# Preln attention and quantised dense stage on eight cores: values decayed and summed by single groups, chunk 4 transposed behind values 3, output bias added ahead of the dense stage

## The chip, the cores and the metric

The kernel runs on the 8 cores of one Trainium2 chip. Each core runs the same program on its own data. The metric is the device time in microseconds (us) of the slowest core. The time before is 367.07 us, the median of 3 runs (366.97 to 367.76).

## The reference, cut to what matters

```python
def step(kv, inp):                      # linear attention with decay, one scan over the sequence
    qi, ki, vi = inp
    scores = einsum('bhid,bhjd->bhij', qi, ki) * diag
    o_intra = einsum('bhij,bhje->bhie', scores, vi)
    o_inter = einsum('bhid,bhde->bhie', qi * q_dec, kv)
    kv = blk * kv + einsum('bhjd,bhje->bhde', ki * k_dec, vi)
    return kv, o_intra + o_inter

x = x + attention(layernorm(x), wq, wk, wv, wo)        # x: 2 x 2048 x 512, 16 heads of 128, 4 k/v groups
x = x + ffn(layernorm(x), ...)
# ffn: relu(x @ w_up + b_up + x @ a @ b) @ w_down + b_down + ... ; 4-bit weights with a scale for 64 rows,
# both products with a low-rank term (rank 16)
```

Queries and keys are rotated by position, and each of the 16 heads has its own decay rate. A head with a fast decay forgets all but the last chunks, one with a slow decay (group 3 above all) remembers all of them.

## The kernel before, in words

Each core owns 512 rows of the output (4 chunks of 128 rows) of one of the two sequences. It computes keys and values of all 16 chunks of its window of 2048 rows. Chunks 0 to 11 are the prefix; they only feed the sums of decayed key-value products. Chunks 12 to 15 are the core's own. Products are done in three matmuls of single-pass fp32r, each operand split into a high and a low part (`split_product`, lines 194 to 196).

Each engine has a list of its work in a fixed, hand-written order, with semaphores between the engines. For prefix chunk n the work is:

- TensorE (PE): `keys(n)` (12 matmuls into `bank_k`), `transpose_x(n+1)` (L623), `values(n)` (12 matmuls into `bank_v`), `state_sums(n-1)` (into `bank_st`). `keys(n+1)` waits for the low part of the transposed chunk n+1.
- VectorE (DVE): `rotate_keys(n)` (L990 to L992), `low_decayed(n-1, u)` (L1005), `low_of_transposed` of chunk n+1 (L966), `low_keys(n)` (L1000), every second chunk `statistics` (L913, L916) for later chunks.
- ScalarE (ACT): `high_decayed` (L1294), `high_of_transposed` (L1272), `copy_values` (L1287), `high_keys` (L1277), `normalize` (L1250).
- GpSimd (POOL): `add_keys(n)` (L1501), then `decay_values(n, u)` (L1519, one operation a group), for some chunks `norm_scale` (L1489 to L1495) or `low_weight` (L1482).

The decayed values of a chunk live in the two tiles `vd[0]` (groups 2 and 3) and `vd[1]` (groups 0 and 1). There is one copy of each, so the decay of chunk n may write a tile only when the sums of chunk n-1 have read it. Groups 2 and 3 are decayed, split and summed as one unit: one count of `vd_ready`, `vd_hi_ready`, `vd_lo_ready` and `sum_ready` for both. Ahead of `add_keys(n)`, for n from 3 to 12, POOL waits until DVE has made the low part of this unit:

```python
if 2 < n <= PRE_CHUNKS:
    pool.wait_ge(vd_lo_ready, 2 * (n - 1) + 1)
add_keys(n)
```

After the prefix the kernel does the own chunks, the queries, 16 steps (t = 0 to 15) of scores, outputs and output projection, and then the dense stage. In the dense stage a weight piece i is loaded into one of 4 stage tiles and its scales into the ring of weights. Pieces 0 to 5 are centred on ACT and scaled on POOL (L1547), the later ones scaled on DVE (L1083). DVE then adds the low-rank product from `bank_lora` (`whole_weight`, L1087), ACT makes the high part (L1259), POOL the low part (L1482). The bias `b_down` is loaded over the low parts of the own values (`v_own`) and added to the residual by POOL (`residual`, L1557) during the steps with down pieces 1, 3, 5 and 7. The load of piece i waits until stage tile i-4 has been read, and the DMA issues of SyncE (SP) stand in a fixed order too.

## Time and profile before

| | |
|---|---|
| median of 3 runs | 367.07 us |
| the profiled execution | 367.93 us |
| its span on the slowest core (core 0) | 366.1 us |
| spans of the 8 cores | 364.5 to 366.1 us |
| PE busy | 353.5 us (97%) |
| DVE, ACT, POOL busy | 269.0, 187.2, 252.9 us |
| granted TensorE clock, mean of a core | 0.990 to 0.992 |

The span is the time from the first to the last instruction of a core; the profiled execution's own time is 1.8 us longer than its span. Busy times are of the whole span, so what an engine costs must be read from the stretch in which it is waited for.

### The profile page before, as it was taken

The page shows a single profiled execution, that of the slowest core. Times are in us where ns is not written, and L with a number is a line of the kernel's source. Part 1 is how long each engine was busy: PE and PEld are TensorE (multiplying, and loading weights), DVE is VectorE, ACT ScalarE, POOL GpSimd, SP SyncE. Part 2 cuts the span into 40 slices and gives each one's busy share as a digit, 9 for nine tenths or more (in the row PEclk, how much of TensorE's full clock was granted, in tenths as well). Part 3 has the DMA queues.
Part 4 walks back from the last instruction along what each step waited for, and adds up shares of the span by engine and source line. Part 5 has one row for each costly group of instructions (what it writes and reads, how often), then busy time and mean ns, then how long its engine had stood idle before and what let it go on. Part 6 is the DMA issues. An engine that isn't in the chain of part 4 may idle for free.

```text
span 366.1 us, 5190 instructions; the slowest of 8 cores (364.5 to 366.1 us)
## 1 busy us (share of the span) xinstructions
PE 353.5 (97%) x1744; PEld 298.5 (82%) x1744; DVE 269.0 (73%) x450; ACT 187.2 (51%) x320; POOL 252.9 (69%) x206
## 2 busy tenths in 40 slices
PE   7898999999999999999999999999999999999995
PEld 5687888888778878888888888888898888888884
DVE  5888768877879993987566466536969997889812
ACT  4555646556567866867545564454655324231310
POOL 1456867788888874966643765564368999999950
PEclk9999999999999999989999999999999999999999
DMA  7994000001000440742053434499537899798503
GB/s 178 288 326 150 2 2 0 0 2 57 2 1 0 81 121 0 195 152 65 23 144 88 115 57 88 135 184 210 105 74 155 186 246 180 188 157 196 59 0 115
DMA packets 23641, 39.60 MB, mean 108 GB/s; under 512 B 3136, under 2 KB 5952, under 8 KB 23616
## 3 DMA queue, kind: packets, MB, share of 16 engines
q1 hardware_dynamic: 23616, 39.28, 45.2%
q8 instruction: 14, 0.23, 0.3%
q14 instruction: 11, 0.09, 0.1%
HBM read 38.22 MB, written 1.05 MB: 107 GB/s over the span
## 4 chain that ended last, share of the span: by engine, by line
PE 80%; DVE 7%; POOL 5%; issue 2%; DMA 2%; ACT 2%; SPq 1%; DVEq 0%; POOLq 0%
PE bank_st L194 13%; PE bank_st L196 13%; PE bank_st L195 13%; PE bank_tr L719 4%; PE bank_k L194 4%; PE bank_k L196 4%; PE bank_k L195 4%; PE bank_v L196 3%; PE bank_v L194 3%; PE bank_v L195 3%; PE bank_tr L194 3%; PE bank_tr L195 3%; PE bank_tr L196 3%; POOL arena L1519 2%; DMA arena<-in_x 2%
## 5 line engine op out<-in xcount | busy, mean ns | idle before, releaser
L1482 POOL TENSOR_TENSOR w_ring_r<-w_ring,w_ring_r 128x512 fp32r<-128x512 f32 (+1 forms) x67 | 91.1, 1373 | 39.4 <-ACT w_ring_r L1259 39.0
L1519 POOL TENSOR_TENSOR arena<-arena,k_decay 128x512 f32<-128x512 f32 (+3 forms) x52 | 54.4, 1072 | 11.3 <-PE bank_st L196 10.5
L1259 ACT CAST w_ring_r<-w_ring 128x512 fp32r<-128x512 f32 (+1 forms) x71 | 41.9, 607 | 39.1 <-DVE w_ring L1087 36.9
L1083 DVE SCALAR_TENSOR_TENSOR w_ring<-arena,w_ring 128x512 f32<-128x512 int32 x26 | 36.1, 1389 | 0.0
L1294 ACT CAST arena_r<-arena 128x1024 fp32r<-128x1024 f32 (+6 forms) x30 | 25.7, 869 | 17.8 <-POOL arena L1519 17.8
L194 PE MATMUL bank_st<-xt_own_r,w_ring_r 128*128 128x512 f32 (+1 forms) x96 | 34.5, 359 | 0.0
L195 PE MATMUL bank_st<-xt_own_r,w_ring_r 128*128 128x512 f32 (+1 forms) x96 | 34.2, 356 | 0.0
L196 PE MATMUL bank_st<-xt_own_r,w_ring_r 128*128 128x512 f32 (+1 forms) x96 | 34.1, 356 | 0.0
L1005 DVE TENSOR_TENSOR arena_r<-arena,arena_r 128x1024 fp32r<-128x1024 f32 (+6 forms) x30 | 32.8, 1118 | 0.8 <-ACT arena_r L1294 0.7
L1501 POOL TENSOR_TENSOR arena<-arena,rot 128x384 f32<-128x384 f32 (+1 forms) x16 | 22.6, 1415 | 13.2 <-DVE arena_r L1005 12.7
L1533 POOL TENSOR_TENSOR rot<-rot,arena 128x512 f32<-128x512 f32 x16 | 20.7, 1295 | 13.9 <-ACT rot L1311 13.9
L1552 POOL TENSOR_TENSOR kt_own_r<-kt_own,kt_own_r 128x512 fp32r<-128x512 f32 x16 | 25.1, 1572 | 3.7 <-DVE kt_own_r L1098 3.6
L1060 DVE TENSOR_TENSOR bank_tr<-bank_tr,arena 128x512 f32<-128x512 f32 x16 | 11.2, 697 | 22.3 <-PE bank_tr L196 22.3
L194 PE MATMUL bank_st<-w_ring_r,arena_r 128*128 128x512 f32 (+1 forms) x68 | 26.5, 389 | 0.0
L196 PE MATMUL bank_st<-w_ring_r,arena_r 128*128 128x512 f32 (+1 forms) x68 | 26.3, 386 | 0.0
L195 PE MATMUL bank_st<-w_ring_r,arena_r 128*128 128x512 f32 (+1 forms) x68 | 26.2, 386 | 0.0
L1539 POOL TENSOR_TENSOR states_r<-states,states_r 16x512 fp32r<-16x512 f32 x10 | 13.6, 1365 | 17.3 <-ACT states_r L1335 16.9
L194 PE MATMUL bank_st<-arena_r 128*128 128x512 f32 (+3 forms) x52 | 20.4, 392 | 3.4 <-DVE arena_r L1005 1.8
L1098 DVE CAST kt_own_r<-kt_own 128x512 fp32r<-128x512 f32 x16 | 13.2, 826 | 13.9 <-ACT kt_own L1361 13.9
L1000 DVE TENSOR_TENSOR arena_r<-arena,arena_r 128x384 fp32r<-128x384 f32 (+1 forms) x15 | 14.3, 951 | 10.4 <-ACT arena_r L1277 10.4
L194 PEld LDWEIGHTS bank_st<-xt_own_r,w_ring_r 128*128 128x128 f32 x96 | 18.2, 190 | 2.9 <-issue 0.3
L196 PEld LDWEIGHTS bank_st<-xt_own_r,w_ring_r 128*128 128x128 f32 x96 | 18.2, 190 | 2.5
(175 smaller groups left out, 1016.0 us busy)
## 6 DMA issues: line engine op xcount, KB each, us to landing
w_ring<-in_w_attn SPq DMA_DIRECT2D x32, 256.0 KB, 4.5
arena<-in_w_ffn SPq DMA_DIRECT2D x32, 256.0 KB, 5.5
w_ring<-in_w_scale SPq DMA_DIRECT2D x64, 128.0 KB, 5.5
arena<-in_x SPq DMA_DIRECT2D x5, 512.0 KB, 9.3
states<-in_lora SPq DMA_DIRECT2D x10, 256.0 KB, 4.5
w_ring<-in_w_attn SPq DMA_DIRECT2D x8, 192.0 KB, 6.4
x_own<-in_x SPq DMA_DIRECT2D x2, 512.0 KB, 10.0
arena<-in_c_q_decay SPq DMA_DIRECT2D x4, 256.0 KB, 5.1
```

The lines of the kernel that those rows point to most:

```text
L194: pe.matmul(out, ll, rh, start=first, stop=False, **how)
L195: pe.matmul(out, lh, rl, start=False, stop=False, **how)
L196: return pe.matmul(out, lh, rh, start=False, stop=last, **how)
L1005: dve.tensor_tensor(lo, full, hi.bitcast(F32), ALU.subtract).then_inc(vd_lo_ready, 1)
L1083: dve.scalar_tensor_tensor(w_full(p), stage[u % STAGES].bitcast(I32), CENTER, w_full(p), ALU.subtract, ALU.mult)\
L1259: act.copy(w_hi(p)[:, cols], w_full(p)[:, cols]).then_inc(w_hi_ready, 1)
L1294: act.copy(hi, full).then_inc(vd_hi_ready, 1)
L1482: pool.tensor_tensor(lo, full, hi.bitcast(F32), ALU.subtract).then_inc(w_lo_pool, 1)
L1501: pool.tensor_tensor(k, k, rot_b(n)[:, c0:W], ALU.add).then_inc(k_added, 1)
L1519: ins = pool.tensor_tensor(dst[:, heads, :], v, dec, ALU.mult)
L1533: pool.tensor_tensor(rot_b(hh), rot_b(hh), sin, ALU.mult).then_inc(q_rotated, 1)
L1552: pool.tensor_tensor(lo, full, hi.bitcast(F32), ALU.subtract).then_inc(h_lo_ready, 1)
```

## The change: what it does, and the diff

1. **Units.** In the prefix the values are decayed, split and summed in three units, group 2, group 3, and groups 0 and 1 together (`PREFIX_UNITS`), each with its own count. The own chunks keep two. POOL's wait ahead of `add_keys` goes.
2. **Order in the prefix.** `values(2)` and `values(3)` come ahead of the transposes of chunks 3 and 4. DVE makes the low parts of groups 2 and 3 ahead of `rotate_keys(n)` and the low part of the keys last in an iteration. The x chunks 2 and 3 are loaded, normalised and counted singly; chunk 3 is scaled by POOL. `norm_scale(4)` of POOL stands between the decays of groups 2 and 3 of chunk 2.
3. **Front.** Low parts of weight pieces 3 and 6 move from POOL to DVE, those of 4 and 5 from DVE to POOL. Pieces 6 and 7 are loaded ahead of the rotation tables, whose first part now has two chunks. The four query weights that were split in chunks 7 to 10 are split in chunks 4 to 7.
4. **Dense stage.** `b_down` is loaded ahead of piece 8 instead of piece 12. POOL adds it to the residual behind the low parts of pieces 0, 3 and 4 and in the step of down piece 1. DVE scales each weight two pieces ahead of its `whole_weight`.

```diff
-LN_GROUPS = ((0,), (1,)) + tuple((n, n + 1) for n in range(2, CHUNKS, 2)) + ...
+LN_GROUPS = ((0,), (1,), (2,), (3,)) + tuple((n, n + 1) for n in range(4, CHUNKS, 2)) + ...
-LN_ON_POOL = (3, 4, 5)
+LN_ON_POOL = (3, 4, 5, 6)
+PREFIX_UNITS = ((2,), (3,), (0, 1))
+SCALE_AHEAD = 2
-    LOW_ON_DVE = (0, 1, 4, 5, 7)
+    LOW_ON_DVE = (0, 1, 3, 6, 7)
@@ SyncE, dense stage
         for i in range(FFN_AHEAD, len(FFN_PIECES)):
+            if i == FFN_AHEAD + 2:
+                sp.wait_ge(ob_ready, TASKS)
+                sp.dma_start(b_down, dram["b_down"][0:1, :].partition_broadcast(P)).then_inc(b_down_loaded, 16)
             load_piece(FFN_FIRST + i)
-            if i == 12:
-                sp.wait_ge(ob_ready, TASKS)
-                sp.dma_start(b_down, ...).then_inc(b_down_loaded, 16)
@@ TensorE
-        state_sums(0, (1,))
+        state_sums(0, HALVES[1])
+        values(2)
         transpose_x(3)
-        values(2)
         state_sums(1)
         for n in range(3, CHUNKS):
             keys(n)
+            if n == 3:
+                values(n)
             if n + 1 < CHUNKS:
                 transpose_x(n + 1)
-            values(n)
+            if n > 3:
+                values(n)
@@ GpSimd, prefix
-        for n in range(2, CHUNKS):
-            if 2 < n <= PRE_CHUNKS:
-                pool.wait_ge(vd_lo_ready, 2 * (n - 1) + 1)
+        add_keys(2)
+        decay_values(2, 0)
+        norm_scale(4)
+        decay_values(2, 1)
+        decay_values(2, 2)
+        for n in range(3, CHUNKS):
             add_keys(n)
...
-            if 7 <= n < 11:
-                low_weight(2 * KT + n - 7)
+            if 4 <= n < 8:
+                low_weight(2 * KT + n - 4)
@@ GpSimd, dense stage
         for i in range(FFN_AHEAD - 1):
+            if i == 1:
+                residual(0)
             if i == STAGES:
                 scale_weight(4)
                 scale_weight(5)
+                residual(1)
             low_weight(FFN_FIRST + i)
+        residual(2)
...
-            if side == "down" and m in (1, 3, 5, 7):
-                residual(m // 2)
+            if side == "down" and m == 1:
+                residual(3)
@@ VectorE, dense stage
+        for i in range(POOL_TILES, FFN_AHEAD + SCALE_AHEAD):
+            scale_weight(i)
         for i, (side, m) in enumerate(STEPS):
             if side == "up":
                 high_hidden(m)
             if i + FFN_AHEAD < len(FFN_PIECES):
                 whole_weight(i + FFN_AHEAD)
+            if i + FFN_AHEAD + SCALE_AHEAD < len(FFN_PIECES):
+                scale_weight(i + FFN_AHEAD + SCALE_AHEAD)
```

POOL in chunks 2 and 3, before. L1519 is the decay of one group (512 columns for groups 2 and 3, fewer for group 1), L1489 to L1495 the normalisation, L1501 the addition of the rotated keys.

```order
L1501 TENSOR_TENSOR arena<-arena,rot 128x384 [waits k_rotated]
L1519 TENSOR_TENSOR arena<-arena,k_decay 128x512 [waits sum_ready,v_copied]
L1519 TENSOR_TENSOR arena<-arena,k_decay 128x512
L1519 TENSOR_TENSOR arena<-arena,k_decay 128x256 [waits sum_ready,v_copied]
L1501 TENSOR_TENSOR arena<-arena,rot 128x384 [waits k_rotated,vd_lo_ready]
```

The same stretch of POOL now (L1552 is the addition, L1571 the decay, L1540 to L1546 the normalisation of chunks 4 and 5).

```order
L1552 TENSOR_TENSOR arena<-arena,rot 128x384 [waits k_rotated]
L1571 TENSOR_TENSOR arena<-arena,k_decay 128x512 [waits sum_ready,v_copied]
L1540 TENSOR_TENSOR ln_ve<-ln_mv,ln_eps 128x2 [waits ln_chain]
L1542 TENSOR_TENSOR ln_rstd<-ln_ve,ln_power 128x2 [waits ln_ve_pool]
L1544 TENSOR_TENSOR ln_t_83<-ln_mv,ln_rstd 128x2 [waits ln_rstd_pool]
L1546 TENSOR_TENSOR ln_nmr<-ln_zero,ln_t_83 128x2 [waits ln_mr_pool]
L1571 TENSOR_TENSOR arena<-arena,k_decay 128x512 [waits sum_ready,v_copied]
L1571 TENSOR_TENSOR arena<-arena,k_decay 128x256 [waits sum_ready,v_copied]
L1552 TENSOR_TENSOR arena<-arena,rot 128x384 [waits k_rotated]
```

The second group has a wait of its own, the normalisation stands between the two groups, and the wait for `vd_lo_ready` is gone from the addition.

POOL at the start of the dense stage, now (L1533 low part of a weight, L1609 the bias onto the residual, L1599 the scaling of pieces 4 and 5, L1604 the low part of the hidden tile).

```order
L1533 TENSOR_TENSOR w_ring_r<-w_ring,w_ring_r 128x512 [waits w_hi_ready]
L1609 TENSOR_TENSOR x_own<-x_own,v_own 128x512 [waits b_down_loaded,xn_ready]
L1533 TENSOR_TENSOR w_ring_r<-w_ring,w_ring_r 128x512 [waits w_hi_ready] x3
L1599 TENSOR_TENSOR w_ring<-arena,w_ring 128x512 [waits w_loaded2,stage_centered]
L1599 TENSOR_TENSOR w_ring<-arena,w_ring 128x512 [waits w_loaded3,stage_centered]
L1609 TENSOR_TENSOR x_own<-x_own,v_own 128x512 [waits b_down_loaded,xn_ready]
L1533 TENSOR_TENSOR w_ring_r<-w_ring,w_ring_r 128x512 [waits w_hi_ready]
L1609 TENSOR_TENSOR x_own<-x_own,v_own 128x512 [waits b_down_loaded,xn_ready]
L1604 TENSOR_TENSOR kt_own_r<-kt_own,kt_own_r 128x512 [waits h_hi_ready]
```

Before, the first four rows of L1533 (L1482 there) followed each other and none of the three additions of the bias stood here: the first now waits for the load of the bias ahead of the low part of piece 1.

## Rows read from the trace of the kernel before

**Rows 1.** Page, busy time of PE in the whole span.
```profile
PE 353.5 (97%) x1744; PEld 298.5 (82%) x1744; DVE 269.0 (73%) x450; ACT 187.2 (51%) x320; POOL 252.9 (69%) x206
```

**Rows 2.** Waits of PE, whole span: total us, times, longest.
```profile
PE bank_st L194 <- DVE arena_r L1005: 1.8, 4, 0.9
PE bank_v L194 <- DVE w_ring_r L955: 1.5, 1, 1.5
PE bank_st L194 <- DVE arena_r L1000: 1.3, 1, 1.3
```

**Rows 3.** Timeline of PE, end of values 2 and sums 1: start, us, instruction.
```profile
28.05 0.34 PE L196 MATMUL bank_v<-w_ring_r,arena_r 128*128 128x384 f32 x1
29.65 0.50 PE L194 MATMUL bank_st<-arena_r 128*128 128x512 f32 x1 [1.26 <-DVE arena_r L1000]
```

**Rows 4.** Timeline of PE: keys 4 begin, sums 3 and sums 6 wait.
```profile
37.97 0.34 PE L194 MATMUL bank_k<-w_ring_r,arena_r 128*128 128x384 f32 x1
43.63 0.47 PE L194 MATMUL bank_st<-arena_r 128*128 128x512 f32 x1 [0.87 <-DVE arena_r L1005]
...
64.37 0.47 PE L194 MATMUL bank_st<-arena_r 128*128 128x512 f32 x1 [0.40 <-DVE arena_r L1005]
```

**Rows 5.** Timeline of POOL: decays of chunk 2, a normalisation, addition of keys.
```profile
31.46 2.78 POOL L1519 TENSOR_TENSOR arena<-arena,k_decay 128x512 f32<-128x512 f32 x3 [0.83 <-PE bank_st L196]
...
41.80 0.19 POOL L1489 TENSOR_TENSOR ln_ve<-ln_mv,ln_eps 128x2 f32<-128x2 f32 x1
...
43.84 1.02 POOL L1501 TENSOR_TENSOR arena<-arena,rot 128x384 f32<-128x384 f32 x1
```

**Rows 6.** Timeline of DVE: low keys alone and beside POOL, transposed, statistics.
```profile
31.20 0.56 DVE L1000 TENSOR_TENSOR arena_r<-arena,arena_r 128x384 fp32r<-128x384 f32 x1 [0.43 <-ACT arena_r L1277]
...
43.75 0.68 DVE L966 TENSOR_TENSOR arena_r<-bank_tr,arena_r 128x512 fp32r<-128x512 f32 x1
...
46.78 1.27 DVE L913 BATCH_NORM_STATS2 ln_stats<-arena 128x6 f32<-128x512 f32 x2
...
66.15 1.44 DVE L1000 TENSOR_TENSOR arena_r<-arena,arena_r 128x384 fp32r<-128x384 f32 x1 [0.86 <-ACT arena_r L1277]
```

**Rows 7.** Timeline of ACT: high parts of a transposed chunk and of keys.
```profile
42.18 0.58 ACT L1272 CAST arena_r<-bank_tr 128x512 fp32r<-128x512 f32 x1
...
44.89 0.51 ACT L1277 CAST arena_r<-arena 128x384 fp32r<-128x384 f32 x1 [1.61 <-POOL arena L1501]
```

**Rows 8.** Windows: stretch, length, PE, PEld, DVE, ACT, POOL busy, PEclk, DMA share, GB/s.
```profile
45.45:100.35 54.90, 53.93 (x270) 45.82 (x269) 44.20 (x85) 30.51 (x50) 43.49 (x40) 1.00 0.04 10
151.00:166.00 15.00, 15.00 (x67) 12.83 (x66) 12.55 (x21) 9.85 (x18) 10.40 (x9) 0.81 0.59 172
260.00:261.00 1.00, 1.00 (x6) 0.84 (x5) 0.88 (x5) 0.00 (x0) 0.00 (x0) 1.00 0.97 96
```

**Rows 9.** Timeline of PE: last output of attention, first up product, low-rank product 9.
```profile
258.09 0.40 PE L736 MATMUL bank_tr<-arena_r,v_own_r 128*128 128x512 f32 x1
...
265.24 0.36 PE L194 MATMUL bank_st<-xt_own_r,w_ring_r 128*128 128x256 f32 x1
...
280.07 0.35 PE L769 MATMUL bank_v<-states_r 128*128 128x256 f32 x1 [0.82 <-DVE w_ring L1087]
```

**Rows 10.** Timeline of POOL: low part of piece 1, one addition of the bias.
```profile
262.67 1.29 POOL L1482 TENSOR_TENSOR w_ring_r<-w_ring,w_ring_r 128x512 fp32r<-128x512 f32 x1 [2.69 <-ACT w_ring_r L1259]
...
297.60 1.62 POOL L1557 TENSOR_TENSOR x_own<-x_own,v_own 128x512 f32<-128x512 f32 x1
```

**Rows 11.** Timeline of DVE, first hidden tile; groups by line, scaling of weights.
```profile
275.04 0.43 DVE L1098 CAST kt_own_r<-kt_own 128x512 fp32r<-128x512 f32 x1 [1.97 <-ACT kt_own L1361]
...
L1083 DVE SCALAR_TENSOR_TENSOR w_ring<-arena,w_ring 128x512 f32<-128x512 int32 x26 | 36.1, 1389 | 0.0
```

**Rows 12.** Page, DMA issues: count, KB each, us from issue to landing.
```profile
arena<-in_c_cos SPq DMA_DIRECT2D x1, 256.0 KB, 2.7
...
v_own<-in_b_down SPq DMA_DIRECT2D x1, 256.0 KB, 6.3
```

More of the change, by code:

```diff
@@ L459, in program, with units, unit_of, units_until @@
         for w, j in ((w_ring_r, 0), (w_ring_r, 1), (w_ring, 1)))
-    def live_vd(n, u):
-        return DH * next(h for h in range(2 * GROUP) if h % GROUP >= first_live[n][HALVES[u][h // GROUP]])
+    def units(n):
+        return PREFIX_UNITS if n < PRE_CHUNKS else HALVES
+    def unit_of(n, g):
+        return next(i for i, unit in enumerate(units(n)) if g in unit)
+    def units_until(n, i=-1):
+        return sum(len(units(m)) for m in range(n)) + range(len(units(n)))[i] + 1
+    def unit_vd(n, i):
+        unit = units(n)[i]
+        live = [(g % 2 * GROUP + first_live[n][g]) * DH for g in unit if first_live[n][g] < GROUP]
+        return vd[0 if unit[0] in HALVES[0] else 1], slice(live[0], (unit[-1] % 2 + 1) * W)
     def q_slot(hh):
@@ L540, in load_tok_tables @@
         def load_tok_tables(i):
-            chunks = slice(0, 4) if i == 0 else slice(4, CHUNKS)
+            chunks = slice(0, 2) if i == 0 else slice(2, CHUNKS)
             cols = slice(chunks.start * HALF, chunks.stop * HALF)
@@ L568, in _ @@
         sp.dma_start(b_up, dram["b_up"]).then_inc(ffn_tables_loaded, 16)
-        for i in range(5, ln_group_of(PRE_CHUNKS)):
+        for i in range(6, ln_group_of(PRE_CHUNKS)):
             load_x(i)
@@ L843, in _ @@
         transpose_x(2)
[L844 removed]
+        state_sums(0, HALVES[0])
         keys(2)
[L846 removed]
+        state_sums(0, HALVES[1])
+        values(2)
         transpose_x(3)
[L848 removed]
         state_sums(1)
@@ L1123, in _ @@
         low_decayed(0, 0)
+        low_decayed(0, 1)
         low_of_transposed(("x", 2))
+        low_decayed(0, 2)
+        statistics(3)
         rotate_keys(1)
-        low_decayed(0, 1)
-        statistics(3)
+        low_decayed(1, 0)
+        low_decayed(1, 1)
+        low_keys(1)
         rotate_keys(2)
-        low_decayed(1, 0)
-        low_keys(1)
+        low_decayed(1, 2)
         low_of_transposed(("x", 3))
-        low_decayed(1, 1)
+        statistics(4)
         low_keys(2)
-        statistics(4)
-        for n in range(3, PRE_CHUNKS + 1):
-            rotate_keys(n)
-            for u in range(2):
-                low_decayed(n - 1, u)
+        low_decayed(2, 0)
+        rotate_keys(3)
+        low_decayed(2, 1)
+        low_decayed(2, 2)
+        low_keys(3)
+        low_of_transposed(("x", 4))
+        dve.wait_ge(late_hi_ready, 1)
+        dve.tensor_tensor(late_lo, late_full, late_hi.bitcast(F32), ALU.subtract).then_inc(late_lo_ready, 1)
+        statistics(5)
+        for n in range(4, PRE_CHUNKS + 1):
+            if n == PRE_CHUNKS:
+                rotate_keys(n)
+            low_decayed(n - 1, 0)
+            low_decayed(n - 1, 1)
+            if n < PRE_CHUNKS:
+                rotate_keys(n)
+            low_decayed(n - 1, 2)
             low_of_transposed(("x", n + 1))
@@ L1289, in copy_values, with high_decayed @@
                 act.copy(v_own_hi[:, n - PRE_CHUNKS, :], bank_v[:, :]).then_inc(v_hi_ready, 1)
-        def high_decayed(n, u):
-            act.wait_ge(vd_ready, 2 * n + u + 1)
-            hi, _, full = (t[:, live_vd(n, u):2 * W] for t in vd[u])
+        def high_decayed(n, i):
+            act.wait_ge(vd_ready, units_until(n, i))
+            tile, cols = unit_vd(n, i)
+            hi, _, full = (t[:, cols] for t in tile)
             act.copy(hi, full).then_inc(vd_hi_ready, 1)
```

135 lines of the change are left out of this document (73 added, 62 removed).

## The prediction

> **What bounds the kernel now.** I read the page first. PE is busy for 353.5 of 366.1 us [rows 1], so only what PE waits for can be won, and anything that PE newly waits for is lost. Hence the second view, the waits of PE [rows 2]. In the prefix PE waits once for the low part of the keys (1.3 us, ahead of sums 1), four times for the low part of the decayed values (1.8 us together, ahead of sums 3, 4, 5 or 6), and once at the front for the low part of a value weight (1.5 us). The reader is to see that these waits are few and short, that all end on DVE, and that all but the front one stand at the start of a `state_sums`.
>
> The third view, the timeline of PE, gives the true price of a wait. A matmul with 384 columns is shown 0.34 us long [rows 3], and in a full pipeline the next starts about 0.17 us after it. Between the last matmul of values 2 at 28.05 and the first of sums 1 at 29.65 lie 1.60 us, so this wait costs 1.60 - 0.17 = 1.43 us and not 1.26. The pipeline adds some 0.16 us to each wait. The five waits of the prefix thus cost 1.3 + 1.8 + 5 x 0.16 = 3.9 us. In the dense stage one wait stands out, 0.82 us for `whole_weight(7)` at 280.07 [rows 9], with the pipeline 1.0 us. So 4.9 us, 1.3% of the time, is the most that the change can win beside the front.
>
> **The change part by part: prefix.** No matmul is added or removed, and the count of columns is the same. What moves is when PE may go on.
>
> *Front.* The low part of piece 4 no longer stands on DVE behind the normalisation of chunk 1, but on POOL, which only waits for the cast. Part of the 1.5 us [rows 2] goes, but the transposes of chunk 1 still need that normalisation. I let keys 1 begin 1.0 us earlier (bounds 0 and 1.5).
>
> *Sums 1.* Groups 2 and 3 are decayed, cast and subtracted one after the other, and PE starts on group 2 when group 3 is still on its way. Walking the new lists with the old durations, the low keys of chunk 1 are ready near 27.7, so sums 1 begin 1.9 us before the 29.65 of rows 3.
>
> *Keys 4.* Here a new chain ends. The low part of transposed chunk 3 is done near 29.5. Then DVE makes the statistics of chunks 4 and 5 (1.27 for the two, with the aggregation 1.5 [rows 6]), POOL the normalisation (41.80 to 43.84: 2.04 [rows 5]), which now stands ahead of the decays of group 3 and group 1 (1.7 of the 2.78 for three [rows 5]) and these ahead of the addition of keys 3 (1.02 [rows 5]). ACT's list then has the high keys (0.51) and only behind them the high part of chunk 4 (0.58) [rows 7], and DVE its low part (0.68 [rows 6]). 29.5 + 1.5 + 2.0 + 1.7 + 1.0 + 0.5 + 0.6 + 0.7, with some 0.2 between engines, is 37.7. Keys 4 began at 37.97 [rows 4]. So the lead of PE shrinks to 0.3 us here: what is late next behind the removed waits is POOL's normalisation, queued between two decays.
>
> *Keys 5 to sums 6.* From 37.97 to 45.45 PE took 7.48 us, 1.03 of them the wait of sums 3 with its pipeline [rows 4]; without it a chunk is 6.4 us, so keys 5 could begin at 44.1. The low part of group 1 stands behind the late weights and the statistics of chunks 6 and 7 on DVE, and I add 0.6 for it: 44.7, against 45.45 (the left edge of the first window in rows 8). The lead is 0.75. Behind it lie the three smaller waits of sums 4 to 6, the last 0.40 [rows 4]; they are what is left of the 1.8, 0.9 plus pipeline, 1.3 together. The cover that must hold is the slack of DVE: from 45.45 to 100.35 it is busy for 44.20 of 54.90 and PE for 53.93 [rows 8]. I take all three as gone. The prefix gives -2.0 us. Its ends: 0 if the chain at keys 4 is 2 us longer than summed, -3.9 if it hides.
>
> *Four query weights split in chunks 4 to 7.* POOL pays 1.3 us for each either way [rows 10]; nothing waits for them before the queries. At nothing, hidden by POOL's idle time (43.49 busy of 54.90 [rows 8]).
>
> *Contention.* The low keys took 0.56 us at 31.20 and 1.44 at 66.15, when POOL was in its decays [rows 6], 0.88 more. POOL's wait ahead of `add_keys`, which kept it off while DVE made the low part of groups 2 and 3, is gone. The Trainium skill, SBUF — State Buffer, § Who interferes with whom, states that a VectorE instruction with two SBUF inputs and a GpSimd instruction that reads SBUF exclude each other for the whole instruction. By that rule the trace agrees with 0.88 us, and the rule speaks against this change. In my sum it costs nothing as long as it stays inside DVE's slack; where it does not is the third rival.
>
> **The change part by part: dense stage.** *Scaling ahead.* `whole_weight(7)` stood behind a scaling and a cast. Two scalings (1.39 each on average [rows 11]) now stand in the 1.97 us in which DVE idled before the first hidden tile [rows 11]. Two take 2.8 with POOL beside, less if alone, and the tile is not waited for at once. The wait at 280.07 goes: -1.0 us.
>
> *Bias.* POOL now waits for `b_down` ahead of the low part of piece 1, and `up(0)` waits for that part. The load may be issued when the last output matmul, started at 258.09, is done, some 258.5 [rows 9]. Landing took 6.3 us in a loaded queue and 2.7 for the same size in an idle one [rows 12]: 264.8 or 261.2. At 260 to 261 the DMA engines are 0.97 busy with pieces 6 and 7 [rows 8], so I go nearer to the loaded row: 263.9. POOL then adds (1.62 with DVE beside [rows 10], I take 1.45) and makes the low part (1.29 [rows 10]): 266.65. `up(0)` started at 265.24 [rows 9], so PE loses 1.4 us. The ends: a landing before 262.5 costs nothing, since the high part of piece 1 came only for 262.67; at 264.8 it is 264.8 + 1.6 + 1.3 - 265.2 = 2.5. Behind the waiting instruction are queued three low parts, two scalings (which free the stage tiles for pieces 8 and 9) and two more additions; POOL had 2.7 us idle there before [rows 10], and they fit. The additions taken from the later steps (1.62 each) save nothing, since PE has no wait there.
>
> **Sum.** -2.0 - 1.0 + 1.4 = -1.6 us. The profiled execution took 367.93 us for a span of 366.1, so it would take 366.3. It lies 0.86 above the median of the runs; the median becomes 367.07 - 1.6 = 365.5.
>
> **The rivals.** *The bias lands in time.* Then the 1.4 us are not paid and the sum is -3.0: 364.1 us. For it: nothing else is issued behind pieces 6 and 7 until POOL has scaled piece 4. Against: the 6.3 us of the only row of this load [rows 12].
>
> *The chain at keys 4 eats the prefix.* If POOL's normalisation and decays take 1.5 us more there (the three decays took 2.78, but POOL's times grow beside DVE as DVE's do), PE arrives later than before and wins back only the smaller waits: -0.6 in the prefix, with the dense stage -0.2: 366.9 us. The change then does what it says at sums 1 and it shows nowhere.
>
> *DVE becomes the bound of the prefix.* In the 54.90 us of seven chunks it has 54.9 - 44.2 = 10.7 us free, 9.7 measured against PE's 53.93 [rows 8], 1.39 a chunk. With four low parts a chunk and POOL never held back, two more collisions a chunk at 0.88 cost 7 x 1.76 = 12.3: DVE needs 56.5, 1.6 more than the stretch took, and with the dense stage's +0.4 the kernel takes 369.1 us, slower than before. It decides from 1.39 / 0.88 = 1.6 added collisions a chunk. For it: the 1.44 of rows 6. Against: the first low parts can run while POOL waits for sums.
>
> *The granted clock.* It is 0.81 for 15 us [rows 8], which costs 15 x 0.19 = 2.8 us. If a denser PE doubled that stretch, the sum would be +1.2: 368.3 us. Nothing in the rows ties the stretch to the prefix.
>
> **How the numbers follow.** My forecast, 365.5, gets 0.42, with a range of its own from 364.4 to 366.3; the bias in time 0.24, the eaten prefix 0.18, DVE as the bound 0.12, the clock 0.04. A measurement of this kernel can tell 0.2%, 0.73 us, from no change. Faster than 366.34: 0.42 + 0.24, 0.66. Within: 0.18. Slower than 367.80: 0.12 + 0.04 = 0.16. The range from 363.7 to 368.2 takes in both ends of the bias, most of the bounds of the prefix and the eaten prefix, and leaves out most of the third rival and the far end of the first.
>
> **What would show it.** Right: sums 1 begin near 27.7 and without the 1.26 of rows 3; keys 4 begin near 37.7 behind DVE's low part, with POOL's normalisation in the chain; no wait of PE above 0.2 from 50 to 95; a wait of PE for POOL's L1533 ahead of the first up product, about 1.4, with `b_down` landing as the releaser of L1609; nothing in front of low-rank product 9. Wrong: sums that wait for L1026 in chunks 5 to 11, DVE above 0.95 busy there, a start of `up(0)` without wait, or a longer 0.81 stretch.

## The result, and the profile after

The changed kernel takes 376.08 us (median of 4, 375.62 to 377.06) beside 367.1 of the kernel before: 1.0244 times as long, 95% interval 1.0218 to 1.0271. The prediction was 365.5 us, in a range from 363.7 to 368.2. The profiled execution took 375.62 us. Four of the experiments below (bias_back, prefix_alone, bias_alone, bias_behind) and the kernel before beside them ran with cores 0 to 3 at a lower granted clock throughout, so for these only cores 4 to 7 are compared.

The cores differ more than before (there 364.5 to 366.1), and the longest spans go with the lowest clock. Core, span, mean granted clock:

```profile
core 4: 369.2 us, clock 1.000
...
core 6: 373.8 us, clock 0.991
```

Waits of PE on core 6 (total us, times, longest), the answer to [rows 2]:

```profile
PE bank_st L197 <- POOL w_ring_r L1533: 3.5, 1, 3.5
PE bank_st L197 <- DVE arena_r L1026: 3.0, 6, 0.9
...
PE bank_tr L638 <- ACT arena L1289: 1.1, 3, 0.6
PE bank_v L786 <- DVE w_ring L1110: 1.0, 1, 1.0
PE bank_v L197 <- POOL w_ring_r L1533: 0.9, 2, 0.7
PE bank_k L197 <- DVE arena_r L986: 0.9, 2, 0.5
PE bank_st L197 <- DVE arena_r L1020: 0.6, 1, 0.6
```

The wait for the low keys is halved, 1.3 to 0.6. The waits for low decayed values, which the change was to remove, are now six and longer together. At the top stands POOL's low part of a weight (L1533), ahead of the first up product. In the timelines of PE, SyncE and POOL:

```profile
266.28 0.39 PE L199 MATMUL bank_st<-w_ring_r,arena_r 128*128 128x512 f32 x1
270.20 0.55 PE L197 MATMUL bank_st<-xt_own_r,w_ring_r 128*128 128x256 f32 x1 [3.53 <-POOL w_ring_r L1533]
...
259.84 0.33 SPq L621 DMA_DIRECT2D v_own<-in_b_down  x1
...
260.01 1.30 POOL L1533 TENSOR_TENSOR w_ring_r<-w_ring,w_ring_r 128x512 fp32r<-128x512 f32 x1 [3.79 <-ACT w_ring_r L1298]
267.61 1.26 POOL L1609 TENSOR_TENSOR x_own<-x_own,v_own 128x512 f32<-128x512 f32 x1 [6.31 <-DMA v_own<-in_b_down]
268.84 3.73 POOL L1533 TENSOR_TENSOR w_ring_r<-w_ring,w_ring_r 128x512 fp32r<-128x512 f32 x3
```

`b_down` is issued at 259.84, POOL adds it at 267.61, 7.8 us later, and the low part of piece 1 follows behind it. Right behind the gap the clock falls. Windows (length, PE, PEld, DVE, ACT, POOL busy, PEclk, DMA share, GB/s):

```profile
46.76:103.03 56.27, 54.14 (x270) 45.55 (x269) 51.55 (x95) 31.36 (x57) 46.85 (x40) 1.00 0.03 10
150.00:166.00 16.00, 15.59 (x72) 12.45 (x72) 14.53 (x24) 11.90 (x22) 13.34 (x11) 1.00 0.80 196
...
268.80:275.60 6.80, 5.40 (x25) 5.43 (x26) 2.48 (x11) 1.69 (x3) 6.80 (x7) 0.50 0.09 22
```

PE ran at 0.50, the 1.2 GHz level, for 6.8 us (cores 0 to 3 for 3.4 us; behind this gap cores 4, 5 and 7 stayed at 1.00). The stretch of 0.81 that [rows 8] show is gone. The first window holds the same seven chunks as in [rows 8]: it took 56.27 us for 54.90, and DVE is busy for 51.55 for 44.20, with the same arithmetic in 95 instructions for 85.

The stages show where the time goes. Each number is the distance between the first matmuls of two stages in the timeline of PE; within a kernel the cores agree to 0.1 us, unless the clock falls. Columns: keys 1 to 3, keys 3 to 4, 4 to 5, 5 to 7, 7 to 8, 8 to 12, keys 12 to the first query, queries to the first up product, from there to the first down product, and to the last matmul.

| kernel, core | k1-3 | k3-4 | k4-5 | k5-7 | k7-8 | k8-12 | k12-q | q-up | up-down | down-end |
|---|---|---|---|---|---|---|---|---|---|---|
| before, 4 | 14.96 | 6.54 | 7.48 | 13.73 | 7.20 | 33.98 | 37.42 | 127.49 | 15.14 | 81.53 |
| after, 4 | 14.65 | 9.11 | 6.46 | 12.89 | 8.82 | 34.52 | 37.07 | 128.54 | 15.22 | 82.12 |
| after, 6 | 14.66 | 9.11 | 6.46 | 12.89 | 8.84 | 34.54 | 37.05 | 130.12 | 17.57 | 82.15 |

With the clock at 1.00, queries to first up product of the unchanged code takes 126.5 us (scale_alone below), so the stretch of 0.81 had cost 1.0 us on core 4 and 1.15 on core 0 (127.64), where all of its 15.2 us lie in this stage. Three places lose: keys 3 to 4 (2.6), keys 7 to 8 (1.6), and the entry of the dense stage (2.0 on core 4, 3.6 on core 6, which then loses 2.4 more before the first down product, in the half clock). In the chain to keys 4 (POOL, DVE, ACT, PE, core 6):

```profile
33.19 1.18 POOL L1542 TENSOR_TENSOR ln_rstd<-ln_ve,ln_power 128x2 f32<-128x2 f32 x1
...
34.87 1.61 POOL L1571 TENSOR_TENSOR arena<-arena,k_decay 128x512 f32<-128x512 f32 x2
36.44 1.01 POOL L1552 TENSOR_TENSOR arena<-arena,rot 128x384 f32<-128x384 f32 x1
...
36.59 2.58 DVE L1026 TENSOR_TENSOR arena_r<-arena,arena_r 128x512 fp32r<-128x512 f32 x2 [1.79 <-ACT arena_r L1334]
...
37.90 0.58 ACT L1311 CAST arena_r<-bank_tr 128x512 fp32r<-128x512 f32 x1
...
38.05 0.50 PE L197 MATMUL bank_st<-arena_r 128*128 128x512 f32 x1 [0.87 <-DVE arena_r L1026]
39.23 0.38 PE L197 MATMUL bank_st<-arena_r 128*128 128x256 f32 x1 [0.22 <-DVE arena_r L1026]
40.30 0.44 PE L197 MATMUL bank_k<-w_ring_r,arena_r 128*128 128x384 f32 x1 [0.45 <-DVE arena_r L986]
```

The two low parts of DVE take 2.58 us together, 1.29 each, beside POOL's addition and decays (0.68 at 21.70, where POOL does nothing), and keys 4 wait behind both. Into keys 8 the chain is this (POOL, DVE and PE, core 6):

```profile
58.74 1.29 POOL L1533 TENSOR_TENSOR w_ring_r<-w_ring,w_ring_r 128x512 fp32r<-128x512 f32 x1
59.99 1.00 POOL L1552 TENSOR_TENSOR arena<-arena,rot 128x384 f32<-128x384 f32 x1
60.97 3.13 POOL L1571 TENSOR_TENSOR arena<-arena,k_decay 128x512 f32<-128x512 f32 x3
...
63.32 3.02 DVE L1026 TENSOR_TENSOR arena_r<-arena,arena_r 128x512 fp32r<-128x512 f32 x2 [0.91 <-ACT arena_r L1334]
...
66.40 0.50 PE L197 MATMUL bank_st<-arena_r 128*128 128x512 f32 x1 [0.64 <-DVE arena_r L1026]
```

A split of a query weight stands on POOL ahead of the addition of keys 6 and the decays, for which the sums of chunk 6 wait.

### The profile page after: what moved, and what is told of

Same layout as the page of the kernel before. It is cut to its first block, busy times and chain, and to the rows that moved or that the text cites. A ratio compares the mean times of both kernels' runs of the same rounds, so it can differ in the third digit from the quotient of the medians.

```text
span 373.8 us, 5217 instructions; the slowest of 8 cores (369.2 to 373.8 us)
## 1 busy us (share of the span) xinstructions
PE 356.2 (95%) x1744; PEld 298.8 (80%) x1744; DVE 275.6 (74%) x459; ACT 188.3 (50%) x332; POOL 256.5 (69%) x210
## 4 chain that ended last, share of the span: by engine, by line
PE 67%; DVE 16%; DMA 5%; issue 4%; POOL 3%; ACT 3%; SPq 1%; DVEq 0%; POOLq 0%
PE bank_st L197 11%; PE bank_st L199 11%; PE bank_st L198 11%; DVE arena_r L1026 4%; PE bank_tr L736 4%; PE bank_v L197 3%; PE bank_k L197 3%; PE bank_v L199 3%; PE bank_v L198 3%; PE bank_k L199 3%; PE bank_k L198 3%; PE bank_tr L197 3%; PE bank_tr L198 3%; PE bank_tr L199 3%; DMA v_own<-in_b_down 2%
## 5 line engine op out<-in xcount | busy, mean ns | idle before, releaser
L1533 POOL TENSOR_TENSOR w_ring_r<-w_ring,w_ring_r 128x512 fp32r<-128x512 f32 (+1 forms) x67 | 94.0, 1418 | 35.4 <-ACT w_ring_r L1298 35.0
L1571 POOL TENSOR_TENSOR arena<-arena,k_decay 128x512 f32<-128x512 f32 (+3 forms) x52 | 57.2, 1126 | 5.8 <-PE bank_st L199 5.8
L1026 DVE TENSOR_TENSOR arena_r<-arena,arena_r 128x512 fp32r<-128x512 f32 (+6 forms) x42 | 45.0, 1095 | 4.6 <-ACT arena_r L1334 4.5
L197 PE MATMUL bank_st<-xt_own_r,w_ring_r 128*128 128x512 f32 (+1 forms) x96 | 35.5, 370 | 3.7 <-POOL w_ring_r L1533 3.5
L1334 ACT CAST arena_r<-arena 128x512 fp32r<-128x512 f32 (+6 forms) x42 | 28.0, 673 | 14.6 <-POOL arena L1571 13.8
L198 PE MATMUL bank_st<-xt_own_r,w_ring_r 128*128 128x512 f32 (+1 forms) x96 | 35.0, 365 | 0.0
L199 PE MATMUL bank_st<-xt_own_r,w_ring_r 128*128 128x512 f32 (+1 forms) x96 | 35.0, 365 | 0.0
L1552 POOL TENSOR_TENSOR arena<-arena,rot 128x384 f32<-128x384 f32 (+1 forms) x16 | 21.7, 1354 | 15.7 <-DVE rot L1012 12.2
L1102 DVE SCALAR_TENSOR_TENSOR w_ring<-arena,w_ring 128x512 f32<-128x512 int32 x26 | 32.2, 1242 | 0.0
L1121 DVE CAST kt_own_r<-kt_own 128x512 fp32r<-128x512 f32 x16 | 16.0, 1002 | 18.2 <-ACT kt_own L1402 18.2
L1604 POOL TENSOR_TENSOR kt_own_r<-kt_own,kt_own_r 128x512 fp32r<-128x512 f32 x16 | 22.9, 1430 | 8.4 <-DVE kt_own_r L1121 8.3
L1402 ACT ACTIVATE kt_own<-bank_st,b_up 128x512 f32<-128x512 f32 x16 | 11.0, 689 | 32.3 <-PE bank_st L199 30.1
L197 PEld LDWEIGHTS bank_st<-xt_own_r,w_ring_r 128*128 128x128 f32 x96 | 19.3, 201 | 6.7 <-issue 3.9
L199 PEld LDWEIGHTS bank_st<-xt_own_r,w_ring_r 128*128 128x128 f32 x96 | 19.2, 200 | 2.6
```

The source lines that it names most:

```text
L197: pe.matmul(out, ll, rh, start=first, stop=False, **how)
L198: pe.matmul(out, lh, rl, start=False, stop=False, **how)
L199: return pe.matmul(out, lh, rh, start=False, stop=last, **how)
L1026: dve.tensor_tensor(lo, full, hi.bitcast(F32), ALU.subtract).then_inc(vd_lo_ready, 1)
L1102: dve.scalar_tensor_tensor(w_full(p), stage[u % STAGES].bitcast(I32), CENTER, w_full(p), ALU.subtract, ALU.mult)\
L1334: act.copy(hi, full).then_inc(vd_hi_ready, 1)
```

## The experiments

Theory A: the bias at the entry of the dense stage makes most of the loss. Theory B: it is made in the prefix. Times are medians, with the kernel before beside them on the same chip. The code below is cut to the lines that matter.

**Parts alone.** The spans are those of cores 4 to 7, medians over the executions (before: 365.7 us).

```diff
@@ bias_back: the change, with the bias as before
-            if i == FFN_AHEAD + 2: load of b_down
+            if i == 12: load of b_down
-        residual(0..2) among the low parts, residual(3) behind down 1
+            if side == "down" and m in (1, 3, 5, 7): residual(m // 2)
@@ prefix_alone: bias_back, and in each step
-            whole_weight(i + FFN_AHEAD); scale_weight(i + FFN_AHEAD + 2)
+            scale_weight(i + FFN_AHEAD); whole_weight(i + FFN_AHEAD)
@@ bias_alone: the kernel before with the bias lines of the change
@@ bias_behind: the change, and on POOL
         low_weight(FFN_FIRST + 0..4)
+        residual(0); residual(1); residual(2)
```

> The changed kernel with the load of b_down and the four residual additions back where they stood before; the scaling two ahead and the prefix as changed. Theory A (the bias stands in POOL's path: PE idle 3.7 to 4.2 us ahead of the first up product, then 3.4 to 6.8 us at granted clock 0.5, some 6 to 8 us of the 9.0 lost): first up product no later than 0.4 us after the last low-rank product of x1, no clock of 0.5 after 260, 368 to 370 us. Theory B (the loss is made in the prefix by the single groups, the bias costs the 1.4 us of the prediction): 374 to 375 us.

> Only the prefix part of the change (units, order of the helpers, loads, query weights at 4 to 7), the dense stage as before: no scaling ahead, bias as before. Theory A: 1.0 us over bias_back if the scaling ahead is worth what the prediction said, so 369 to 371 us; the queries begin 1.9 us later than before, and it stays open whether the stretch at 0.81 around 151:166 comes back (with it 369 to 370.5, without it 366 to 367.5). Theory B: 374 to 376 us. A third theory (the two-ahead scaling makes DVE late for low-rank product 9): faster than bias_back by about 0.3 us.

> The kernel before with the bias part alone: b_down loaded behind piece 7, residuals 0 to 3 where the change puts them. Theory A: PE idle 3.5 to 4.5 us ahead of the first up product and some cores at clock 0.5 behind it, 372 to 375 us. Theory B: 368.5 us (1.4 over before). If the scaling ahead is a part of the loss (its two scales use the POOL's port when POOL splits): b_down lands and POOL waits as in the change, but time under 371 us.

> The changed kernel with residuals 0 to 2 of POOL moved behind the five splits of the first dense pieces, the load of b_down left early. Theory A (it is the place of the wait in POOL's row that costs, not the early load): PE's wait ahead of the first up product goes, no clock of 0.5, 368 to 371 us; POOL may wait for b_down up to 1 us ahead of the first low part of a hidden tile. A rival (the early transfer itself slows the pieces of weights that share the DMA queues): first up product still over 2 us late, 373 us or more.

| cores 4 to 7 | span | k3-4 | k7-8 | q-up | up-down | down-end |
|---|---|---|---|---|---|---|
| bias_back | 368.8 | 9.11 | 8.83 | 127.67 | 14.65 | 82.58 |
| prefix_alone | 368.3 | 9.11 | 8.82 | 127.68 | 15.16 | 81.62 |
| bias_alone | 369.8 | 6.53 | 7.20 | 129.9 to 131.0 | 15.09 to 17.77 | 81.5 |
| bias_behind | 370.8 | 9.11 | 8.84 | 127.65 | 16.25 | 83.1 |

All four show the 0.81 stretch near 150 (127.5 in q-up for the unchanged code). Neither theory holds alone. The prefix costs 2.6 us (368.3 against 365.7), the bias 4.1 (369.8). The scaling ahead wins 0.5 before the first down product and loses 1.0 behind it, so prefix_alone is 0.5 us faster than bias_back and not 1.0 slower; of its three theories the third, 0.3 faster, came nearest. In bias_behind the gap is gone, as A said, but three additions in a row on POOL cost 1.6 us further on (16.25 against the 14.65 of bias_back). POOL on core 5 does not wait for the load there:

```profile
275.68 4.86 POOL L1609 TENSOR_TENSOR x_own<-x_own,v_own 128x512 f32<-128x512 f32 x3
```

So what POOL does at this place must be paid, wait or no wait. In bias_alone PE waits up to 3.4 us ahead of `up(0)`, and on three of cores 4 to 7 the clock fell to 0.5 behind it.

**The change again, and the causes in the prefix.** The times from here on are again those of the slowest of all eight cores. The kernel before took 366.7 us beside splits_alone, keys4_early, keys4_scale1 and bias_first, and 366.9 beside the others.

```diff
@@ after_again: the change, unaltered
@@ prefix_q7: prefix_alone, on ScalarE and POOL
-            if 4 <= n < 8: split of query weight n - 4
+            if 7 <= n < 11: split of query weight n - 7
@@ prefix_norm4: prefix_alone, on POOL
-        norm_scale(4)
         decay_values(2, 1)
         decay_values(2, 2)
+        norm_scale(4)
@@ scale_alone: the kernel before with the scaling two pieces ahead
@@ splits_alone: the kernel before with the query weights split in chunks 4 to 7
```

> The changed kernel itself, unaltered, beside its parts. Theory A: keys 3 to keys 4 takes 9.1 us (6.5 before), keys 7 to keys 8 8.8 us (7.2 before); PE idle 2 to 4.3 us ahead of the first up product; granted clock 0.5 behind that gap on some cores, whose time from first up to first down product is then 16.5 to 17.6 us and 15.2 us on the others. Whether the stretch at 0.81 (15 us around 150:166) is there is open: if the change itself removes it, it is absent here too; if it belongs to the chip and the moment, it can be here as in the four runs above, and the whole is then 2.85 us longer.

> prefix_alone with the splits of the first query weights back in chunks 7 to 10 on ScalarE and POOL. Theory Q (four splits of about 1.5 us on POOL in chunks 4 to 7 make norm_scale(6) and the decays of chunk 6 late, which is the loss at keys 8): keys 7 to keys 8 falls from 8.82 us to 7.3 or less, the queries begin 1.3 to 1.8 us earlier, keys 3 to keys 4 stays at 9.1 us. Rival (the third unit of the single groups is late by itself): keys 7 to keys 8 stays over 8.5 us.

> prefix_alone with POOL's normalization of group 4 (2.0 us) moved behind all decays of chunk 2. Theory N (the normalization stands between the first and the second unit of chunk 2, so the sums of chunk 2 and then keys 4 wait): the wait of 1.04 us inside sums 2 and that of 0.4 us behind it go; keys 4 may wait longer for the transposed x of chunk 4, by up to 0.8 us; keys 3 to keys 4 falls from 9.1 to 7.5 to 8.3 us. Rival (the chain to keys 4 goes over the statistics and VectorE, not over POOL's order): keys 3 to keys 4 stays within 0.3 us of 9.1.

> The kernel before with the scaling two pieces ahead alone. From bias_back against prefix_alone: first up to first down product 14.65 us where it was 15.15, first down product to the end 82.6 us where it was 81.6, so 0.4 to 0.5 us slower than before. The prediction's theory: 1.0 us faster than before.

> The kernel before with the splits of the first query weights in chunks 4 to 7 alone, on ScalarE and POOL. Theory Q (the splits make POOL late whatever the units are): keys 7 to keys 8 rises from 7.2 us to 8.3 or more, 368 to 369 us. Rival (they cost only together with the single groups): keys 7 to keys 8 at 7.2 to 7.5 us, no difference that can be told.

| | time, ratio to before (95%) | k3-4 | k4-5 | k7-8 | k8-12 | q-up | up-down | down-end |
|---|---|---|---|---|---|---|---|---|
| after_again | 374.18, 1.020 (1.017 to 1.023) | 9.11 | 6.47 | 8.82 | 34.53 | 127.2 to 128.6 | 15.22 | 82.14 |
| prefix_q7 | 367.82, 1.003 (1.001 to 1.004) | 9.11 | 6.46 | 6.53 | 34.32 | 126.49 | 15.15 | 81.61 |
| prefix_norm4 | 369.56, 1.008 (1.005 to 1.011) | 9.56 | 6.47 | 8.82 | 34.53 | 126.50 | 15.15 | 81.63 |
| scale_alone | 367.31, 1.000 (0.999 to 1.002) | 6.53 | 7.48 | 7.21 | 33.98 | 126.49 | 14.63 | 82.57 |
| splits_alone | 367.44, 1.002 (1.001 to 1.003) | 6.53 | 7.49 | 8.18 | 33.50 | 126.49 | 15.15 | 81.62 |

None has a stretch of 0.81. The kernel before ran with it at first [rows 8] and without it beside these (mean clock 0.999), and bias_back and bias_behind, with the changed prefix, had it. So the change did not remove it. after_again repeats the stages of the prefix, but `b_down` came sooner (table on the bias below), PE's gap was 0.9 to 2.4 us, and on no core did the clock fall behind it: the 0.5 expected on some cores did not come, and the kernel took 374.18 us where it had taken 376.08. Theory Q holds: with the splits back, keys 7 to 8 take 6.53 us, less than before (7.20). POOL on core 4 of prefix_q7 then comes to the addition of keys 6 and the decays at once:

```profile
57.75 0.20 POOL L1544 TENSOR_TENSOR ln_nmr<-ln_zero,ln_t 128x2 f32<-128x2 f32 x1
57.90 1.02 POOL L1550 TENSOR_TENSOR arena<-arena,rot 128x384 f32<-128x384 f32 x1
58.87 3.66 POOL L1569 TENSOR_TENSOR arena<-arena,k_decay 128x512 f32<-128x512 f32 x3
```

In the kernel before the early splits cost 1.0 us there (8.18, just under the 8.3 that Theory Q asked for) and give 0.5 back in keys 8 to 12; with the single groups they cost 2.3. Theory N fell: with the normalization behind the decays of chunk 2, the wait only moves to the transposes of chunk 4, and it is 0.45 us more. Scaling ahead alone is worth nothing that can be told in the time; by its stages it is 0.4 us slower (0.5 won, 0.95 lost), as was expected of it, and the 1.0 us of the prediction is not in it. DVE on core 1 of scale_alone, and then of prefix_norm4, where the dense stage is as before:

```profile
277.44 1.39 DVE L1082 SCALAR_TENSOR_TENSOR w_ring<-arena,w_ring 128x512 f32<-128x512 int32 x1
278.75 1.51 DVE L1101 CAST kt_own_r<-kt_own 128x512 fp32r<-128x512 f32 x1
280.19 0.68 DVE L1090 TENSOR_TENSOR w_ring<-bank_k,w_ring 128x512 f32<-128x512 f32 x1
```

```profile
280.86 0.77 DVE L1122 CAST kt_own_r<-kt_own 128x512 fp32r<-128x512 f32 x1
281.55 1.78 DVE L1103 SCALAR_TENSOR_TENSOR w_ring<-arena,w_ring 128x512 f32<-128x512 int32 x1
283.37 0.69 DVE L1111 TENSOR_TENSOR w_ring<-bank_k,w_ring 128x512 f32<-128x512 f32 x1
```

The three take 3.35 us a step in the new order and 3.12 in the old: the cast of the hidden tile takes 1.51 us where it now falls, and 0.77 where it stood. DVE has no idle time in these steps, so the step gets longer. The first 0.45 us of the loss behind the first down product arise here; the other 0.5 come in two later places that were not followed up.

**Keys 4, and a version that is faster by 0.2 to 0.4%.**

```diff
@@ keys4_early: prefix_q7
 DVE:   statistics(4) ahead of low_keys(1)         (was behind low of x 3)
 POOL:  norm_scale(4) ahead of add_keys(2)         (was behind decay_values(2, 0))
 ACT:   normalize(4) ahead of high_keys(2)         (was behind high_decayed(2, 0))
@@ keys4_scale1: keys4_early, in each step: cast, scale of the next piece, whole_weight
@@ keys4_x_first: keys4_early
-        high_keys(3); high_of_transposed(("x", 4))
+        high_of_transposed(("x", 4)); high_keys(3)
-        low_keys(3); low_of_transposed(("x", 4))
+        low_of_transposed(("x", 4)); low_keys(3)
```

> prefix_q7 with the normalization of group 4 (chunks 4, 5) one place earlier on three engines: its statistics ahead of low_keys(1) on VectorE (idle 1.6 us there, x of the group has landed at 23.0), norm_scale(4) ahead of add_keys(2) on POOL (idle 1.9 us there), normalize(4) ahead of high_keys(2) on ScalarE. Theory N2 (the 9.1 us from keys 3 to keys 4 are the normalization, in POOL's row between the units of chunk 2 and in front of the transposes of chunk 4): 6.5 to 7.2 us from keys 3 to keys 4, the queries begin 1.9 to 2.6 us earlier than in prefix_q7, no clock of 0.5 near 40; 364.5 to 366 us where the kernel before takes 366.9, so about 1.5 us faster. Rival (the two low parts at 1.3 us each on VectorE, in collision with POOL's decays, hold sums 2 whatever the order): keys 3 to keys 4 stays over 8 us, 367 us or more.

> keys4_early with a scaling one piece ahead: the first one ahead of the steps, then in each step cast, scale of the next piece, low-rank sum, which is the cyclic order of the kernel before. Theory (what costs 1.0 us in the down part of scale_alone is the cyclic order, in which the cast of a hidden tile stands where POOL splits and takes 1.51 us instead of 0.8): first down product to the end stays at 81.6 us and first up to first down product falls from 15.15 to 14.2 to 14.7 us, so 0.5 to 1.0 us faster than keys4_early. Rival (any scaling ahead fills VectorE and costs as in scale_alone): 0.3 to 0.5 us slower than keys4_early.

> keys4_early with the two parts of the transposed x of chunk 4 ahead of the parts of keys 3, on ScalarE and on VectorE. In keys4_early the one wait left ahead of keys 4 is 1.45 us: the transposes end at 35.7, and ScalarE takes them up at 36.94, behind high_keys(3), which waits for POOL until 36.5. Theory (the change's own row on ScalarE, with keys 3 ahead of x 4, holds keys 4): the wait falls to 0.3 us or less, keys 3 to keys 4 from 7.96 to 6.6 to 6.9 us, and the time to 364.3 to 364.9 where keys4_early takes 365.5. Rival (the two parts of x wait for VectorE's low parts of chunk 2, 1.84 us until 36.8, all the same): keys 3 to keys 4 stays over 7.5 us.

| | time, ratio to before (95%) | k3-4 | k4-5 | k5-7 | k8-12 | up-down | down-end |
|---|---|---|---|---|---|---|---|
| keys4_early | 365.55, 0.9978 (0.9961 to 0.9996) | 7.96 | 6.47 | 12.89 | 34.32 | 15.15 | 81.62 |
| keys4_scale1 | 365.96, 0.9970 (0.9958 to 0.9981) | 7.96 | 6.47 | 12.89 | 34.31 | 15.02 | 81.87 |
| keys4_x_first | 365.43, 0.9956 (0.9937 to 0.9976) | 6.64 | 7.28 | 13.01 | 34.54 | 15.15 | 81.61 |

keys4_early won 1.15 us of the 2.6, less than N2 said (7.2 at most) and more than its rival; the waits inside sums 2 are gone and the time came out at 365.55. One wait was left (PE, then POOL and ACT, core 1):

```profile
38.75 0.45 PE L197 MATMUL bank_k<-w_ring_r,arena_r 128*128 128x384 f32 x1 [1.30 <-DVE arena_r L987]
...
35.09 1.40 POOL L1550 TENSOR_TENSOR arena<-arena,rot 128x384 f32<-128x384 f32 x1 [0.60 <-DVE rot L1013]
...
36.52 0.51 ACT L1314 CAST arena_r<-arena 128x384 fp32r<-128x384 f32 x1 [0.77 <-POOL arena L1550]
36.94 0.58 ACT L1309 CAST arena_r<-bank_tr 128x512 fp32r<-128x512 f32 x1
```

keys4_x_first takes it away: 6.64 from keys 3 to 4, as expected. But the median core takes 363.0 us in both kernels, for a median of 364.3 before: keys 4 to 12 give the 1.3 us back in small waits, the first at 43.38 for the low part of the last unit. So the time expected for it (364.3 to 364.9) missed. In keys4_scale1 0.25 of the 1.0 us is left behind the first down product, so its theory is right about most of the loss of scale_alone; but the order within a step and the distance of the scaling were altered together, so which of the two does it is not shown. What it wins before is 0.13 for the 0.5 to 0.95 expected, and it is no faster.

**The bias, its load and its additions.**

```diff
@@ bias_first: the change
-            if i == FFN_AHEAD + 2:
+            if i == FFN_AHEAD:
@@ bias_rows: the change, b_down in memory as 128 equal rows
-   dram["b_down"][0:1, :].partition_broadcast(P)
+   dram["b_down"]
@@ bias_load: the change, residuals behind down 1, 3, 5, 7 as before, the load early
```

> The changed kernel with the load of b_down ahead of pieces 6 and 7 of the dense weights in place of behind them. Its issue can't come before the last product of attention (259.5), so the two pieces wait for it. Theory A (b_down lands 6 to 8 us after its issue because it stands behind two pieces in the same queues): it lands within 3 us of the issue, near 262.5, POOL doesn't wait, PE's gap ahead of the first up product goes, queries to first up product 126.5 us, and 371 to 373 us where the change takes 374.2; pieces 6 and 7 land 4 to 5 us later and may move a wait of up to 1 us to the low-rank sums. Rival (the broadcast to 128 partitions takes its 6 us by itself): landing at 265 or later and the gap stays.

> The changed kernel with b_down in memory as 128 equal rows, so that the load reads a row of its own for each partition and not 128 times (and on 8 cores) the same 2 KB; size and place as in the change. Theory R (the one row is what makes it land 4.7 to 8.3 us after its issue, and so differently from core to core): issue to the residual 4 us or less on every core, PE's gap under 0.3 us, queries to first up product 126.5 to 126.8 us, no clock of 0.5 behind it, 372 to 373 us. Rival Q (it waits behind the other loads in its queues, whose landings took 4.4 to 5.9 us there): 4.7 to 8 us as before, 374 us.

> The changed kernel with the residuals back behind the down products and only the load of b_down early. Theory A (the cost is POOL's wait and the additions in front of its splits, the load itself costs nothing): queries to first up product 126.5 us on every core, first up to first down product 14.65 us, down to the end 82.6 us, 370 to 371 us. Rival (the early transfer delays pieces 8 and 9 or the low-rank loads): first up to first down product over 14.9 us or down to the end over 82.8 us.

| | time, ratio to before (95%) | issue to POOL's addition, 8 cores | q-up | up-down | down-end |
|---|---|---|---|---|---|
| after (first profile) | 376.08 | 6.1 to 8.3 | 128.5 to 130.7 | 15.2 to 17.6 | 82.1 |
| after_again | 374.18, 1.020 | 4.7 to 6.3 | 127.2 to 128.6 | 15.22 | 82.14 |
| bias_first | 374.4, 1.020 (1.019 to 1.022) | 3.5 to 7.2 | 126.5 to 129.5 | 15.2 to 16.7 | 82.12 |
| bias_rows | 371.27, 1.012 (1.009 to 1.014) | 3.7 to 5.2 | 126.5 to 127.6 | 15.2 to 15.4 | 82.1 |
| bias_load | 371.12, 1.012 (1.010 to 1.014) | (added late) | 126.50 | 14.64 | 82.6 |

Ahead of the pieces instead of behind them, the load lands neither sooner nor more evenly on most cores, and the time stays: the two pieces ahead of it are not the cause. With a row of its own for each partition POOL has it within 5.2 us on every core, and 2.9 us of the time are gone. On core 1, SyncE and POOL of bias_rows:

```profile
260.02 0.33 SPq L621 DMA_DIRECT2D v_own<-in_b_down  x1
...
263.97 1.29 POOL L1609 TENSOR_TENSOR x_own<-x_own,v_own 128x512 f32<-128x512 f32 x1 [2.48 <-DMA v_own<-in_b_down]
```

Theory R is right in its direction; its bounds (4 us or less, gap under 0.3, 372 us or more) missed, and up to 1.1 us of gap stays. That the one row, read 128 times by each of 8 cores, costs time is shown by the exchange; whether this arises within a core or between the cores was not tried. bias_load has the stages of bias_back in the dense stage (14.65 and 82.58), so the early load costs nothing by itself: it is POOL's wait and its additions in front of splits.

## Why the prediction was wrong, point by point

The median core shows the sum best, since the clock of no single core decides it: before 364.3 us, after_again 370.6, so +6.3 where the prediction had -1.6. Of it 0.5 are the scaling ahead (scale_alone 364.8; predicted -1.0), 2.4 the prefix (bias_load 367.25 less the scaling; predicted -2.0), 3.35 the bias (370.6 less 367.25; predicted +1.4). The steps that failed are, in the prefix, the query weights put at nothing and the chain to keys 4, and in the dense stage the scaling and the size of the bias. The slowest core of an execution lies 0.7 us above the median core before, and 1.8 after; in after_again it was each time a core with a mean clock of 0.995 or less. That makes the 7.3 us of the time. In the first measurement the difference was 9.0: `b_down` reached POOL later, and the clock fell behind the gap on five of eight cores.

- *Front* (-1.0): keys 1 begin at 15.9 us (median of the 104 cores with the new front in all profiles), 16.1 with the old (32 cores), so 0.2.
- *Sums 1* (lead 1.9, begin 27.7): the wait did shrink, from 1.26 [rows 3] to 0.60, but they begin at 29.40. Keys 1 to keys 3 won 0.3 us. DVE was not late, it stood idle (POOL, ACT, DVE, core 6):

```profile
25.10 0.19 POOL L1540 TENSOR_TENSOR ln_ve<-ln_mv,ln_eps 128x1 f32<-128x1 f32 x1
...
27.19 1.01 POOL L1552 TENSOR_TENSOR arena<-arena,rot 128x384 f32<-128x384 f32 x1
...
27.27 0.82 ACT L1289 ACTIVATE arena<-arena,ln_nmr,ln_rstd 128x512 f32<-128x512 f32 x1 [1.52 <-POOL ln_nmr L1546]
28.24 0.51 ACT L1316 CAST arena_r<-arena 128x384 fp32r<-128x384 f32 x1
...
28.78 0.56 DVE L1020 TENSOR_TENSOR arena_r<-arena,arena_r 128x384 fp32r<-128x384 f32 x1 [1.60 <-ACT arena_r L1316]
```

POOL's normalisation of chunk 3 stands ahead of the addition of keys 1 and holds it until 27.19; ACT's high part of the keys and DVE's low part follow. It is the same kind of step as at keys 4, two chunks earlier, and the prediction did not see it.

- *Keys 4* (37.7, lead 0.3): the chain was named rightly, POOL's normalisation between two decays, ACT's high keys ahead of chunk 4. It was mis-sized: 39.69 on core 0, 2 us later, and 2.6 us lost from keys 3. There 1.0 us is already missing at its start (the low part of chunk 3 is done at 30.5, not 29.5), and 1.1 us passes while the high part of chunk 4 is ready and DVE is still busy with two low parts at 1.29 us and the low keys, which the sum did not have. The rival of the eaten prefix had put the delay at 1.5 us and then took the dense stage at -0.2.
- *Keys 5 to sums 6*: the waits of chunks 5 to 7 went, 1.86 us (7.48 + 13.73 against 6.46 + 12.89), where the prediction had 1.75 from keys 4 to sums 6. Which part of the change won them was not tried. The wait of sums 6 did not go.
- *Query weights at nothing*: this step failed. It took POOL's idle share of 50 us as cover, but the 1.3 us stand ahead of the addition of keys 6. They cost 2.3 us at keys 8 (8.82 against 6.53).
- *DVE as the bound*: DVE rose from 44.20 to 51.55 us, 7.35 or at 0.88 each 8.4 collisions in seven chunks (at most, since ten more instructions are in it), 1.2 a chunk where 1.6 would decide. The mechanism was real, at three fifths of the 12.3 us of the rival, yet chunks 5 to 7 ran without a wait. In my sum this cost nothing; at keys 4 it did not. By SBUF — State Buffer, § Who interferes with whom, in the Trainium skill, a VectorE instruction with two SBUF inputs contends with a GpSimd instruction that reads SBUF, and one locks the other out. The trace agrees with 1.29 us for a low part that takes 0.68 alone.
- *Scaling ahead* (-1.0): 0.0 on the clock of the whole and +0.5 on the median core. The wait of 0.98 us at the low-rank product became 0.47 in scale_alone, and 0.95 came back behind it. In the change itself the wait did not even shrink (0.96 at 287.46), since DVE comes late out of POOL's delay.
- *Bias* (+1.4, ends 0 and 2.5): the mechanism was right, down to the releaser; the size was not. From the queries to the first up product the first profile lost 2.0 to 4.2 us, outside the bounds on six of eight cores. The profile of after_again, the fastest of its four executions, lost 0.7 to 2.1 us, inside them, while the median core over all four paid the 3.35 us; so the cost changes from execution to execution with the landing. Until the first down product another 0.6 us goes (15.22 against 14.64 in bias_load), of which 0.4 comes back behind it; the sum had let the additions fit for nothing. In the first profile issue was 1.3 us later than the 258.5 of the sum on core 6, and POOL had the load 6.1 to 8.3 us after it, not 5.4. One row of this load, from core 0 at a moment when no one waited, had set the upper end [rows 12]. The gap of 3.9 us then cost clock as well.
- *The granted clock*: the rival with a longer 0.81 did not come, but its price was wrong: 15.2 us of it cost 1.15 us on core 0, not 2.8. The fall to 0.5 was not among the rivals.
